# SBUF tiles of a graph kernel laid out in three groups, so that weights and moving operands of TensorE start at chosen distances modulo 512 bytes

## The chip, the cores and the metric

The kernel runs on one core of one Trainium2 chip. The metric is the device time in microseconds of one execution. Before the change it is 678.48 us (median of 3 runs, 678.06 to 678.51).

## The reference

There are 16 independent graphs of 512 nodes with 256 features. For each graph the adjacency becomes a 0/1 matrix H, two hypergraph convolutions with a hidden width of 512 are applied with ReLU and layer norm between them, and a second layer weights each node by a softmax over a score made with the raw adjacency. Cut to what matters:

```python
def hypergraph_conv(x, adj, W, b):
    H = (adj != 0).astype(x.dtype)
    w = adj.reshape(N, -1)[:, :C]                  # first row of adj
    xw = einsum('ncd,hd->nch', x, W)
    Dn = 1 / einsum('nce,ne->nc', H, w)            # 0 where not positive
    Be = 1 / H.sum(axis=1)
    m = Be[:, :, None] * einsum('nce,nch->neh', H, xw)
    return Dn[:, :, None] * einsum('nce,neh->nch', H, m) + b

h = layer_norm(relu(hypergraph_conv(x, adj, W1, b1)), gamma, beta)
x = layernorm(x + hypergraph_conv(h, adj, W2, b2) + x)
q, k = split(x @ Wqk);  v = x @ Wv
w = scale * mask * einsum('bid,bid->bi', q, einsum('bij,bjd->bid', adj, k * mask))
out = layernorm(x + softmax(w)[:, :, None] * v)
```

## The kernel before

The program is written by hand: every engine has its own instruction list, and semaphores order them. One graph ("batch" b) is processed per loop iteration, and the iterations are software-pipelined: iteration i of TensorE's list does the second half of graph i-1, the first half of graph i and the first product of graph i+1. A matrix of 512 rows is held as four blocks of 128 rows, one row of each block per partition.

For accuracy most products use a value split in two float32r parts, called hi and lo, so a product appears as two or three matmuls into the same PSUM bank. Every matmul has its own weight load (the profile shows them on PEld) of 128x128, and streams a moving operand of 256 or 512 columns. In the call `pe.matmul(out, weights, moving)` the second argument is the weights and the third the moving operand; the profile's names give them in the other order, so `bank<-x_hi,H` is moving `x_hi` and weights `H`. The steps of one iteration in TensorE's order, with their line in the profile, matmuls per graph, and columns:

| step | line | matmuls | columns | weights | moving |
|---|---|---|---|---|---|
| m2 (second convolution, edges) | L315 | 32 | 256 | H | gy |
| g (first convolution, nodes) | L334 | 16 | 512 | wide (m1) | HT |
| y2 | L343 | 32 | 256 | HT | wide (m2) |
| z | L359 | 24 | 512 | gy | W1T |
| transposes of x1 and z (float32, against ident) | L369, L378, L382 | 24 | 128 | x1, z | ident |
| kT | L399 | 12 | 512 | MT | x1T |
| v | L410 | 24 | 256 | x1T | Wv |
| S | L428 | 24 | 512 | x1T | kT |
| y1 | L439 | 48 | 256 | wide (rT) | W2T |
| m1 (of the next graph) | L315 | 32 | 256 | H | x_hi, x_lo |

Between these steps VectorE (DVE), ScalarE (ACT) and GpSimd (POOL) read the PSUM banks, split results in hi and lo (lines L615, L834 for `wide`, L633, L841, L659, L1259 for `gy`, L645, L899 for rT in `wide`, L641, L894 for x1T, L649, L909 for kT) and compute the norms and scores. The matmuls of the last graphs stand in another order after the loop (`make_m2(LAST - 1)` on).

All tiles are allocated by `sb(...)` at the top, one behind the other in each partition in the order of the calls, and each start is rounded up to a multiple of 32 bytes. All big tiles are multiples of 512 bytes per partition and all slices that matmuls use start at multiples of 512 bytes in their tile, so a tile's start modulo 512 holds for all its operands. The small per-row tiles (count, Be, Dn, stats and so on: 2 to 96 bytes) shift what comes behind them.

Of the kernel before, what the change touches and what calls it, by code (L numbers as in the profile page):

```python
# [5 lines left out]
P = 128  # L6
F32 = mybir.dt.float32
F32R = mybir.dt.float32r
BF16 = mybir.dt.bfloat16
# [7 lines left out]
def graph_kernel(nc, x, adj, nodemask, W1, b1, gamma, beta, W2, b2, Wqk, Wv, out):  # L17
# [3 lines left out]
    B, N, D = x.shape  # L21
    HID = W1.shape[0]
    NB = N // P
    DB = D // P
    HB = HID // P
    BANK = 512
# [4 lines left out]
    with ExitStack() as ctx:  # L31
        def sb(name, shape, dt=F32):
            return ctx.enter_context(nc.sbuf_tensor(name, shape, dt))
# [9 lines left out]
        w_bank, p_bank = 2, 3  # L43


        adj_raw = [sb(f"adj_raw{q}", [P, NB, N]) for q in range(3)]
        x_raw = [sb(f"x_raw{q}", [P, NB, D]) for q in range(2)]
        row0 = [sb(f"row0_{q}", [P, N]) for q in range(2)]
# [4 lines left out]

        HT_bf = sb("HT_bf", [P, NB, NB, P], BF16)
        HT = [sb(f"HT{q}", [P, NB, N], F32R) for q in range(2)]
        count = [sb(f"count{q}", [P, NB]) for q in range(2)]
        Be = [sb(f"Be{q}", [P, NB]) for q in range(2)]
        Dn = [sb(f"Dn{q}", [P, NB]) for q in range(2)]
        degree, inv_count, inv_degree = sb("degree", [P, NB]), sb("inv_count", [P, NB]), sb("inv_degree", [P, NB])


        x_hi, x_lo = sb("x_hi", [P, NB, D], F32R), sb("x_lo", [P, NB, D], F32R)
        base = sb("base", [P, NB, D])
        wide = sb("wide", [P, 2, NB, N], F32R)
        m1_hi, m1_lo = wide[:, 0, 0:2, :], wide[:, 0, 2:4, :]
        m2_hi, m2_lo = wide[:, 1, 0:2, :], wide[:, 1, 2:4, :]
        rT_hi, rT_lo = wide[:, 0], wide[:, 1]
        gy = sb("gy", [P, 2, 2, BANK], F32R)
        gy_hi, gy_lo = gy[:, 0], gy[:, 1]

        z = sb("z", [P, NB, HID])
        r = sb("r", [P, NB, HID])
# [2 lines left out]
        x1T_hi, x1T_lo = sb("x1T_hi", [P, DB, N], F32R), sb("x1T_lo", [P, DB, N], F32R)  # L75
        kT = sb("kT", [P, DB, N])
        kT_hi, kT_lo = sb("kT_hi", [P, DB, N], F32R), sb("kT_lo", [P, DB, N], F32R)
        v = sb("v", [P, 2, BANK])

        w_row = sb("w_row", [1, N])  # L80

        stats = [sb(f"stats{n}", [P, 4, 6]) for n in range(3)]
        moments = [sb(f"moments{n}", [P, 4, 2]) for n in range(3)]
        varp = [sb(f"varp{n}", [P, 4]) for n in range(3)]
        rstd = [sb(f"rstd{n}", [P, 4]) for n in range(3)]
        shift = [sb(f"shift{n}", [P, 4]) for n in range(3)]
        minus_half, eps_col = sb("minus_half", [P, 4]), sb("eps_col", [P, 4])
        w_sum, w_masked, p_col = sb("w_sum", [P, NB]), sb("w_masked", [P, NB]), sb("p_col", [P, NB])
        w_max, w_bias = sb("w_max", [1, 1]), sb("w_bias", [1, 1])
        exp_sum, exp_inv = sb("exp_sum", [1, 1]), sb("exp_inv", [1, 1])  # L90


        ident, ident_bf, ones = sb("ident", [P, P]), sb("ident_bf", [P, P], BF16), sb("ones", [P, P])
        mask_col = sb("mask_col", [P, B, NB])
        b1_row, b2_row = sb("b1_row", [P, HID]), sb("b2_row", [P, D])
        W1T_hi, W1T_lo = sb("W1T_hi", [P, DB, HID], F32R), sb("W1T_lo", [P, DB, HID], F32R)
        W2T_hi, W2T_lo = sb("W2T_hi", [P, HB, D], F32R), sb("W2T_lo", [P, HB, D], F32R)
        MT_hi, MT_lo = sb("MT_hi", [P, DB, D], F32R), sb("MT_lo", [P, DB, D], F32R)
        Wv_hi, Wv_lo = sb("Wv_hi", [P, DB, D], F32R), sb("Wv_lo", [P, DB, D], F32R)
        w2beta = sb("w2beta", [P, D])  # L100
        W2_parts = sb("W2_parts", [P, DB, 16])
        W2_sum, W2_mean, w2beta_col = sb("W2_sum", [P, DB]), sb("W2_mean", [P, DB]), sb("w2beta_col", [P, DB])

        def cols(k, n=P):
            return slice(k * n, (k + 1) * n)
# [1209 lines left out]
```

How the kernel before makes its waits and increments, by code:

```python
        @block.sync  # L213
# [13 lines left out]
            def store_result(b):  # L227
                sp.wait_ge(result_ready, b + 1)
                sp.wait_ge(result_end_ready, b + 1)
                sp.dma_start(out_dram[b], result[:, :, :]).then_inc(stored, 16)
# [21 lines left out]
            def send_row(b):  # L252
                sp.wait_ge(w_ready, b + 1)
                if b >= 1:
                    sp.wait_ge(p_in, 16 * b)
                sp.dma_start(w_row[0:1, :].rearrange("a (p c) -> a p c", c=NB), w_masked[:, :]).then_inc(w_row_in, 16)
            def send_columns(b):
                sp.wait_ge(p_row_ready, b + 1)
                sp.dma_start(p_col[:, :], w_row[0:1, :].rearrange("a (p c) -> a p c", c=NB)).then_inc(p_in, 16)
            for i in range(B - 1):
                if i >= 2:
                    store_result(i - 2)
                if i + 1 < B:
                    sp.wait_ge(H_bf_ready, NB * (i + 1) + NB)
                    sp.wait_ge(HT_ready, NB * (i + 1))
                    sp.dma_start_transpose(HT_bf[:, :, :, :].rearrange("p c e n -> p (c e) n"),
                                           H_bf[:, :, :].rearrange("p c n -> p (c n)")).then_inc(HT_in, 16)
                if i + 2 < B:
                    sp.wait_ge(degree_ready, NB * i + NB)
                    load_row0(i + 2)
                    sp.wait_ge(x_hi_ready, i + 1)
                    sp.wait_ge(x_lo_ready, i + 1)
                    sp.wait_ge(base_ready, i + 1)
                    load_x(i + 2)
                if i >= 1 and i + 1 < B:
```

## Time and profile before

| what | us |
|---|---|
| median of the runs | 678.48 |
| the profiled execution | 679.15 |
| its span, first to last instruction | 677.1 |
| PE busy in the span | 654.1 (97%) |
| PEld busy | 596.6 (88%) |
| DVE busy | 580.8 (86%) |
| ACT busy | 351.4 (52%) |
| POOL busy | 205.7 (30%) |
| mean granted TensorE clock | 0.991 of full speed |

PE rows are matmuls, PEld rows weight loads that overlap them. The busy time of a matmul includes its way through the array (281 ns for one of 256 columns), so neighbours overlap; the rate is read from the distance of starts, not from the duration. The chain that ended last walks back from the last instruction and gives each piece the time that it adds; a piece such as "PE bank L439 x48" is a run of 48 matmuls on that chain, and its time over 48 is the distance from one to the next.

### The profile page before, as it was taken

The numbers are of one execution on the slowest core, as the hardware profiler recorded it, in microseconds if no ns is written. First come the engines' busy times: TensorE is split into PE (matmuls) and PEld (weight loads), VectorE is DVE, ScalarE is ACT, GpSimd is POOL, SyncE is SP. The second block draws the span as 40 slices with busy tenths as digits, with TensorE's granted clock in tenths as the row PEclk, the third lists the DMA queues.
The fourth block names the chain that finished last, engine by engine and source line by source line (L and its number), as shares of the span: only waits on it lengthen the run. The fifth ranks groups of instructions, "written<-read, shape, count | busy, mean of one in ns | idle before, by whom it ended". The sixth has DMA issues, their size and how long they took to land.

```text
span 677.1 us, 11894 instructions
## 1 busy us (share of the span) xinstructions
PE 654.1 (97%) x4382; PEld 596.6 (88%) x4382; DVE 580.8 (86%) x1561; ACT 351.4 (52%) x683; POOL 205.7 (30%) x183
## 2 busy tenths in 40 slices
PE   8989999999999999999999999999999999999992
PEld 7778998989899899989989898998989899898871
DVE  5877989888898988889898889989888998988586
ACT  5554547555554745556474554647455465645322
POOL 0244133242412324241332423233242323323201
PEclk9989999999999999999999999999999999999997
DMA  8743331242333124232322423232142323101001
GB/s 290 140 124 47 109 74 53 68 114 68 79 98 86 52 63 114 75 78 81 80 74 63 110 79 78 62 104 70 64 98 91 77 52 104 35 1 33 1 1 62
DMA packets 75770, 53.43 MB, mean 79 GB/s; under 512 B 45248, under 2 KB 62528, under 8 KB 75712
## 3 DMA queue, kind: packets, MB, share of 16 engines
q1 hardware_dynamic: 75712, 52.66, 28.9%
q8 instruction: 35, 0.57, 0.4%
q14 instruction: 23, 0.19, 0.1%
HBM read 36.34 MB, written 8.39 MB: 66 GB/s over the span
## 4 chain that ended last, share of the span: by engine, by line
PE 87%; DVE 3%; ACT 2%; POOL 1%; issue 0%; POOLq 0%; ACTq 0%
PE bank L315 17%; PE bank L428 12%; PE bank L439 12%; PE bank L359 12%; PE bank L343 9%; PE bank L334 8%; PE bank L399 6%; PE bank L410 6%; PE bank L378 3%; PE bank L369 2%; PE bank L382 1%; POOL gy L1259 1%; DVE stats L850 1%; ACT HT L600 0%; DVE wide L899 0%
## 5 line engine op out<-in xcount | busy, mean ns | idle before, releaser
L439 PE MATMUL bank<-W2T_hi,wide 128*128 128x256 f32 x512 | 93.5, 281 | 0.0
L623 ACT ACTIVATE r<-z 128x512 f32<-128x512 f32 x64 | 40.4, 631 | 100.0 <-DVE z L846 99.6
L1240 POOL TENSOR_TENSOR varp<-moments,eps_col 128x4 f32<-128x4 f32 x48 | 10.0, 208 | 267.0 <-DVE moments L859 267.0
L359 PE MATMUL bank<-W1T_hi,gy 128*128 128x512 f32 x256 | 83.3, 396 | 1.5 <-ACT gy L633 1.5
L439 PEld LDWEIGHTS bank<-W2T_hi,wide 128*128 128x128 f32 x512 | 79.8, 190 | 1.0 <-issue 0.4
L834 DVE SCALAR_TENSOR_TENSOR wide<-bank,Be,wide 128x256 fp32r<-128x256 f32 x128 | 54.1, 474 | 26.5 <-ACT wide L615 26.5
L615 ACT ACTIVATE wide<-bank,Be 128x256 fp32r<-128x256 f32 x128 | 53.7, 471 | 43.4 <-PE bank L315 41.9
L1259 POOL TENSOR_TENSOR gy<-y,gy 128x512 fp32r<-128x512 f32 x32 | 41.9, 1312 | 100.4 <-ACT gy L659 100.4
L439 PE MATMUL bank<-W2T_lo,wide 128*128 128x256 f32 x256 | 71.9, 281 | 0.0
L315 PE MATMUL bank<-gy,H 128*128 128x256 f32 x512 | 64.0, 284 | 3.2 <-POOL gy L1259 3.2
L315 PEld LDWEIGHTS bank<-gy,H 128*128 128x128 f32 x512 | 62.4, 192 | 3.6 <-issue 3.6
L343 PEld LDWEIGHTS bank<-wide,HT 128*128 128x128 f32 x512 | 61.9, 188 | 2.3 <-DVE wide L834 0.9
L343 PE MATMUL bank<-wide,HT 128*128 128x256 f32 x512 | 62.4, 279 | 0.5 <-DVE wide L834 0.5
L334 PE MATMUL bank<-HT,wide 128*128 128x512 f32 x256 | 62.6, 396 | 0.0
L659 ACT ACTIVATE gy<-y 128x512 fp32r<-128x512 f32 x32 | 20.1, 631 | 81.8 <-DVE y L947 81.8
L315 PE MATMUL bank<-x_hi,H 128*128 128x256 f32 x256 | 60.7, 280 | 1.5 <-issue 1.5
L315 PE MATMUL bank<-x_lo,H 128*128 128x256 f32 x256 | 60.5, 279 | 0.0
L1235 POOL TENSOR_TENSOR x_lo<-x_raw,x_hi 128x1024 fp32r<-128x1024 f32 x15 | 36.0, 2400 | 78.1 <-DVE H_bf L807 49.8
L359 PEld LDWEIGHTS bank<-W1T_hi,gy 128*128 128x128 f32 x256 | 48.1, 188 | 12.8 <-ACT gy L633 1.9
L334 PEld LDWEIGHTS bank<-HT,wide 128*128 128x128 f32 x256 | 46.8, 188 | 10.5 <-DVE wide L834 0.4
L359 PE MATMUL bank<-W1T_lo,gy 128*128 128x512 f32 x128 | 50.6, 396 | 0.0
L1243 POOL TENSOR_TENSOR rstd<-varp,minus_half 128x4 f32<-128x4 f32 x48 | 48.5, 1011 | 3.8
(141 smaller groups left out, 1618.3 us busy)
## 6 DMA issues: line engine op xcount, KB each, us to landing
adj_raw<-in_adj_dram SPq DMA_DIRECT2D x15, 1024.0 KB, 5.6
x_raw<-in_x_dram SPq DMA_DIRECT2D x16, 512.0 KB, 3.9
out_dram<-result SPq DMA_DIRECT2D x15, 512.0 KB, 3.2
row<-in_adj_dram SPq DMA_DIRECT2D x16, 256.0 KB, 4.0
maskrow<-in_nodemask_dram SPq DMA_DIRECT2D x16, 256.0 KB, 3.3
adj_raw<-in_adj_dram SPq DMA_DIRECT2D x4, 256.0 KB, 5.0
y<-in_L_gnn_W_dram SPq DMA_DIRECT2D x1, 512.0 KB, 8.3
v<-in_L_gnn_W_dram SPq DMA_DIRECT2D x1, 512.0 KB, 10.5
```

The source lines that it names most:

```text
L315: last = pe.matmul(bank[banks[k // 2]][:, cols(k % 2, D)], H[b % 2][:, c, cols(k)], part[:, c, :], start=(c == 0 and part is hi), stop=(c ...
L334: last = pe.matmul(bank[g_bank[d]][:, :], blocks_of(part)[:, e, cols(d)], HT[b % 2][:, e, :], start=(e == 0 and part is m1_hi), stop=(e == ...
L343: last = pe.matmul(bank[y2_bank[c // 2]][:, cols(c % 2, D)], HT[b % 2][:, e, cols(c)], blocks_of(part)[:, e, :], start=(e == 0 and part is ...
L359: last = pe.matmul(bank[z_bank[c]][:, :], g[:, d, cols(c)], w[:, d, :], start=(d == 0 and g is gy_hi and w is W1T_hi), stop=(d == DB - 1 a ...
L399: last = pe.matmul(bank[kT_bank[a]][:, :], w[:, d, cols(a)], s[:, d, :], start=(d == 0 and s is x1T_hi and w is MT_hi), stop=(d == DB - 1 ...
L410: last = pe.matmul(bank[v_banks(b)[c // 2]][:, cols(c % 2, D)], s[:, d, cols(c)], w[:, d, :], start=(d == 0 and s is x1T_hi and w is Wv_hi ...
L428: last = pe.matmul(bank[S_banks(b)[c]][:, :], s[:, d, cols(c)], t[:, d, :], start=(d == 0 and s is x1T_hi and t is kT_hi), stop=(d == DB - ...
L439: last = pe.matmul(bank[y1_banks(b)[c // 2]][:, cols(c % 2, D)], s[:, k, cols(c)], w[:, k, :], start=(k == 0 and s is rT_hi and w is W2T_h ...
L615: last = act.activation(m_hi[:, h, cols(k, D)], bank[banks[h]][:, cols(k, D)], ACT.Identity, scale=Be[b % 2][:, 2 * h + k:2 * h + k + 1], ...
L834: last = dve.scalar_tensor_tensor(m_lo[:, h, cols(k, D)], bank[banks[h]][:, cols(k, D)], Be[b % 2][:, 2 * h + k:2 * h + k + 1], m_hi[:, h, ...
L1243: pool.tensor_tensor(rstd[n][:, :], varp[n][:, :], minus_half[:, :], ALU.pow).then_inc(rstd_ready[n], 1)
L1259: pool.tensor_tensor(gy_lo[:, h, :], y1[:, h, :], gy_hi[:, h, :].bitcast(F32), ALU.subtract).then_inc(y1_lo_ready, 1)
```

## The change

The order of the `sb(...)` calls changes and nothing else: no shape, type, operation, wait or instruction order. On every engine the instruction list is the same but for line numbers (the code below the allocations moves down by four lines: L315 becomes L319, L439 becomes L443).

The tiles now stand in three groups: first those that start at 128 modulo 512; then six small tiles (count, Be, Dn: 6 starts of 32 bytes, 192 bytes) and the tiles that start at 320; then six more small tiles (degree to p_col, 192 bytes) and the tiles that start at 0. Starts modulo 512 of the programs as built:

| tile | before | after |
|---|---|---|
| adj_raw, x_raw, H_bf, H, HT | 128 | 128 |
| x1T, kT, z, r, y1, y2, x1, result, v, base | 416 | 128 |
| MT | 352 | 128 |
| x_hi, x_lo, wide, gy | 416 | 320 |
| W1T, Wv | 352 | 320 |
| W2T, ident | 352 | 0 |

From these follow the distances, moving operand minus weights, modulo 512:

| step | columns | before | after |
|---|---|---|---|
| m1, m2 (L315) | 256 | 288 | 192 |
| y2 (L343) | 256 | 288 | 192 |
| v (L410) | 256 | 448 | 192 |
| y1 (L439) | 256 | 448 | 192 |
| g (L334) | 512 | 224 | 320 |
| z (L359) | 512 | 448 | 0 |
| kT (L399) | 512 | 64 | 0 |
| S (L428) | 512 | 0 | 0 |
| transposes | 128 | 448 | 384 |

```diff
         HT_bf = sb("HT_bf", [P, NB, NB, P], BF16)
         HT = [sb(f"HT{q}", [P, NB, N], F32R) for q in range(2)]
-        count = [sb(f"count{q}", [P, NB]) for q in range(2)]
-        Be = [sb(f"Be{q}", [P, NB]) for q in range(2)]
-        Dn = [sb(f"Dn{q}", [P, NB]) for q in range(2)]
-        degree, inv_count, inv_degree = sb("degree", [P, NB]), sb("inv_count", [P, NB]), sb("inv_degree", [P, NB])
-
-
-        x_hi, x_lo = sb("x_hi", [P, NB, D], F32R), sb("x_lo", [P, NB, D], F32R)
         base = sb("base", [P, NB, D])
-        wide = sb("wide", [P, 2, NB, N], F32R)
...
-        gy = sb("gy", [P, 2, 2, BANK], F32R)
-        gy_hi, gy_lo = gy[:, 0], gy[:, 1]
 
         z = sb("z", [P, NB, HID])
         r = sb("r", [P, NB, HID])
...
         kT_hi, kT_lo = sb("kT_hi", [P, DB, N], F32R), sb("kT_lo", [P, DB, N], F32R)
+        MT_hi, MT_lo = sb("MT_hi", [P, DB, D], F32R), sb("MT_lo", [P, DB, D], F32R)
         v = sb("v", [P, 2, BANK])
 
         w_row = sb("w_row", [1, N])
 
+        count = [sb(f"count{q}", [P, NB]) for q in range(2)]
+        Be = [sb(f"Be{q}", [P, NB]) for q in range(2)]
+        Dn = [sb(f"Dn{q}", [P, NB]) for q in range(2)]
+
+
+        x_hi, x_lo = sb("x_hi", [P, NB, D], F32R), sb("x_lo", [P, NB, D], F32R)
+        wide = sb("wide", [P, 2, NB, N], F32R)
...
+        gy = sb("gy", [P, 2, 2, BANK], F32R)
+        gy_hi, gy_lo = gy[:, 0], gy[:, 1]
+        W1T_hi, W1T_lo = sb("W1T_hi", [P, DB, HID], F32R), sb("W1T_lo", [P, DB, HID], F32R)
+        Wv_hi, Wv_lo = sb("Wv_hi", [P, DB, D], F32R), sb("Wv_lo", [P, DB, D], F32R)
+
+        degree, inv_count, inv_degree = sb("degree", [P, NB]), sb("inv_count", [P, NB]), sb("inv_degree", [P, NB])
+        w_sum, w_masked, p_col = sb("w_sum", [P, NB]), sb("w_masked", [P, NB]), sb("p_col", [P, NB])
+
+        W2T_hi, W2T_lo = sb("W2T_hi", [P, HB, D], F32R), sb("W2T_lo", [P, HB, D], F32R)
+        b1_row, b2_row = sb("b1_row", [P, HID]), sb("b2_row", [P, D])
+        w2beta = sb("w2beta", [P, D])
+        ident, ones, ident_bf = sb("ident", [P, P]), sb("ones", [P, P]), sb("ident_bf", [P, P], BF16)
+
+        mask_col = sb("mask_col", [P, B, NB])
...
-        w_sum, w_masked, p_col = sb("w_sum", [P, NB]), sb("w_masked", [P, NB]), sb("p_col", [P, NB])
...
-        ident, ident_bf, ones = sb("ident", [P, P]), sb("ident_bf", [P, P], BF16), sb("ones", [P, P])
-        mask_col = sb("mask_col", [P, B, NB])
-        b1_row, b2_row = sb("b1_row", [P, HID]), sb("b2_row", [P, D])
-        W1T_hi, W1T_lo = sb("W1T_hi", [P, DB, HID], F32R), sb("W1T_lo", [P, DB, HID], F32R)
-        W2T_hi, W2T_lo = sb("W2T_hi", [P, HB, D], F32R), sb("W2T_lo", [P, HB, D], F32R)
-        MT_hi, MT_lo = sb("MT_hi", [P, DB, D], F32R), sb("MT_lo", [P, DB, D], F32R)
-        Wv_hi, Wv_lo = sb("Wv_hi", [P, DB, D], F32R), sb("Wv_lo", [P, DB, D], F32R)
```

## Rows read from the trace of the kernel before

**Rows 1.** Section 4 of the page, the chain that ended last, by engine and line

```profile
PE 87%; DVE 3%; ACT 2%; POOL 1%; issue 0%; POOLq 0%; ACTq 0%
PE bank L315 17%; PE bank L428 12%; PE bank L439 12%; PE bank L359 12%; PE bank L343 9%; PE bank L334 8%; PE bank L399 6%; PE bank L410 6%; PE bank L378 3%; PE bank L369 2%; PE bank L382 1%; POOL gy L1259 1%; DVE stats L850 1%; ACT HT L600 0%; DVE wide L899 0%
```

**Rows 2.** Stretches: us, PE PEld DVE ACT POOL busy, clock, DMA

```profile
60.00:99.78 39.78, 39.78 (x270) 36.45 (x269) 35.47 (x98) 21.61 (x42) 12.90 (x11) 1.00 0.29 81
179.34:219.12 39.78, 39.78 (x270) 36.44 (x269) 35.45 (x98) 21.67 (x42) 12.92 (x11) 1.00 0.29 80
577.40:617.20 39.80, 39.80 (x270) 36.46 (x269) 34.27 (x93) 20.72 (x41) 10.51 (x10) 1.00 0.07 22
```

**Rows 3.** The chain from 297.3 to 337.1 us: start, us, piece

```profile
297.32 5.61 PE bank L359 x24
302.93 0.87 PE bank L369 x8
...
305.55 2.77 PE bank L399 x12
308.32 2.74 PE bank L410 x24
311.06 5.46 PE bank L428 x24
316.51 5.66 PE bank L439 x48
322.17 7.47 PE bank L315 x64
329.63 3.73 PE bank L334 x16
333.37 3.73 PE bank L343 x32
```

**Rows 4.** Matmuls in order of time: start, us, from 308 us

```profile
308.16 0.40 PE L410 MATMUL bank<-Wv_hi,x1T_hi 128*128 128x256 f32 x2
...
308.85 0.39 PE L410 MATMUL bank<-Wv_hi,x1T_hi 128*128 128x256 f32 x2
...
310.89 0.63 PE L428 MATMUL bank<-kT_hi,x1T_hi 128*128 128x512 f32 x2
...
312.27 0.62 PE L428 MATMUL bank<-kT_hi,x1T_hi 128*128 128x512 f32 x2
...
315.90 0.62 PE L428 MATMUL bank<-kT_hi,x1T_lo 128*128 128x512 f32 x2
```

**Rows 5.** The same view: L439 of the last graph, from 627 us

```profile
627.21 0.28 PE L439 MATMUL bank<-W2T_lo,wide 128*128 128x256 f32 x1
...
631.85 0.39 PE L410 MATMUL bank<-Wv_hi,x1T_hi 128*128 128x256 f32 x2
```

**Rows 6.** The same view: neighbours on L315, and their weight loads (PEld)

```profile
322.24 0.28 PE L315 MATMUL bank<-x_hi,H 128*128 128x256 f32 x1
322.36 0.28 PE L315 MATMUL bank<-x_lo,H 128*128 128x256 f32 x1
322.47 0.28 PE L315 MATMUL bank<-x_hi,H 128*128 128x256 f32 x1
...
322.24 0.19 PEld L315 LDWEIGHTS bank<-x_lo,H 128*128 128x128 f32 x1
```

**Rows 7.** Timelines around the transposes: PE, then ACT and DVE ahead of them

```profile
302.76 1.04 PE L369 MATMUL bank<-ident,x 128*128 128x128 f32 x8
304.29 0.38 PE L382 MATMUL bank<-ident,z 128*128 128x128 f32 x2
...
301.54 0.59 ACT L627 ACTIVATE x<-y,shift,rstd 128x256 f32<-128x256 f32 x1
...
301.68 2.07 DVE L846 SCALAR_TENSOR_TENSOR z<-bank,Dn,b_row 128x512 f32<-128x512 f32 x3
```

**Rows 8.** The chain after 626 us, where TensorE is not the bound

```profile
633.09 2.54 POOL gy L1259 x2
650.43 0.67 PE bank L369 x4
```

More of the change, by code:

```diff
@@ L55, in graph_kernel @@
         HT = [sb(f"HT{q}", [P, NB, N], F32R) for q in range(2)]
-        count = [sb(f"count{q}", [P, NB]) for q in range(2)]
-        Be = [sb(f"Be{q}", [P, NB]) for q in range(2)]
-        Dn = [sb(f"Dn{q}", [P, NB]) for q in range(2)]
-        degree, inv_count, inv_degree = sb("degree", [P, NB]), sb("inv_count", [P, NB]), sb("inv_degree", [P, NB])
-        x_hi, x_lo = sb("x_hi", [P, NB, D], F32R), sb("x_lo", [P, NB, D], F32R)
-        base = sb("base", [P, NB, D])
-        wide = sb("wide", [P, 2, NB, N], F32R)
-        m1_hi, m1_lo = wide[:, 0, 0:2, :], wide[:, 0, 2:4, :]
-        m2_hi, m2_lo = wide[:, 1, 0:2, :], wide[:, 1, 2:4, :]
-        rT_hi, rT_lo = wide[:, 0], wide[:, 1]
-        gy = sb("gy", [P, 2, 2, BANK], F32R)
-        gy_hi, gy_lo = gy[:, 0], gy[:, 1]
+        base = sb("base", [P, NB, D])
         z = sb("z", [P, NB, HID])
@@ L77, in graph_kernel @@
         kT_hi, kT_lo = sb("kT_hi", [P, DB, N], F32R), sb("kT_lo", [P, DB, N], F32R)
+        MT_hi, MT_lo = sb("MT_hi", [P, DB, D], F32R), sb("MT_lo", [P, DB, D], F32R)
         v = sb("v", [P, 2, BANK])
         w_row = sb("w_row", [1, N])
+        count = [sb(f"count{q}", [P, NB]) for q in range(2)]
[3 more added lines that the diff above has]
+        wide = sb("wide", [P, 2, NB, N], F32R)
+        m1_hi, m1_lo = wide[:, 0, 0:2, :], wide[:, 0, 2:4, :]
+        m2_hi, m2_lo = wide[:, 1, 0:2, :], wide[:, 1, 2:4, :]
+        rT_hi, rT_lo = wide[:, 0], wide[:, 1]
+        gy = sb("gy", [P, 2, 2, BANK], F32R)
[9 more added lines that the diff above has]
+        mask_col = sb("mask_col", [P, B, NB])
+        W2_parts = sb("W2_parts", [P, DB, 16])
+        W2_sum, W2_mean, w2beta_col = sb("W2_sum", [P, DB]), sb("W2_mean", [P, DB]), sb("w2beta_col", [P, DB])
         stats = [sb(f"stats{n}", [P, 4, 6]) for n in range(3)]
@@ L87, in graph_kernel @@
         minus_half, eps_col = sb("minus_half", [P, 4]), sb("eps_col", [P, 4])
-        w_sum, w_masked, p_col = sb("w_sum", [P, NB]), sb("w_masked", [P, NB]), sb("p_col", [P, NB])
         w_max, w_bias = sb("w_max", [1, 1]), sb("w_bias", [1, 1])
         exp_sum, exp_inv = sb("exp_sum", [1, 1]), sb("exp_inv", [1, 1])
-        ident, ident_bf, ones = sb("ident", [P, P]), sb("ident_bf", [P, P], BF16), sb("ones", [P, P])
-        mask_col = sb("mask_col", [P, B, NB])
-        b1_row, b2_row = sb("b1_row", [P, HID]), sb("b2_row", [P, D])
-        W1T_hi, W1T_lo = sb("W1T_hi", [P, DB, HID], F32R), sb("W1T_lo", [P, DB, HID], F32R)
-        W2T_hi, W2T_lo = sb("W2T_hi", [P, HB, D], F32R), sb("W2T_lo", [P, HB, D], F32R)
-        MT_hi, MT_lo = sb("MT_hi", [P, DB, D], F32R), sb("MT_lo", [P, DB, D], F32R)
-        Wv_hi, Wv_lo = sb("Wv_hi", [P, DB, D], F32R), sb("Wv_lo", [P, DB, D], F32R)
-        w2beta = sb("w2beta", [P, D])
-        W2_parts = sb("W2_parts", [P, DB, 16])
-        W2_sum, W2_mean, w2beta_col = sb("W2_sum", [P, DB]), sb("W2_mean", [P, DB]), sb("w2beta_col", [P, DB])
         def cols(k, n=P):
```

## The prediction, written before the changed kernel ran

> **What bounds the kernel now.** I read the chain of waits first. TensorE's matmuls make up 87% of it, spread over all product lines [rows 1]. Then the busy time by stretch: in each stretch of 39.78 us, one graph, PE is busy for 39.78 us, at the full granted clock, while DVE has 35.5, ACT 21.6 and POOL 12.9 [rows 2]. The chain within one graph shows the same thing piece by piece: eight product steps and the transposes follow each other without a gap and add up to 39.78 us [rows 3]. So from 60 to 617 us, 14 graphs, the time is TensorE's issue rate and nothing else, and a change that moves no instruction can act only through how fast each matmul follows the one before.
>
> That rate is not the same for equal shapes, and this is what the reader is to see. By the chain a matmul of 256 columns takes 7.47/64 = 116.7 ns on L315, 3.73/32 = 116.6 on L343, 5.66/48 = 117.9 on L439, but 2.74/24 = 114.2 on L410. One of 512 columns takes 5.61/24 = 233.8 ns on L359, 3.73/16 = 233.1 on L334, 2.77/12 = 230.8 on L399, but 5.46/24 = 227.5 on L428 [rows 3]. The single starts sharpen the two low values: on L410 18 matmuls go from 308.85 to 310.89 us, 113.3 ns each, and on L428 16 go from 312.27 to 315.90, 226.9 ns each [rows 4], twice the former. I take 113.3 per 256 columns and twice this, 226.7, per 512 columns as the floor of this kind of matmul: nothing in the trace runs steadily below it. What lies above it is lost to something that depends on the step.
>
> The weight load of the next matmul starts together with the current matmul (322.24 us on PEld and on PE) and lasts 0.19 us [rows 6]. Both operands are read from SBUF at the same time, so their relative addresses are a possible cause. The distances modulo 512 before fit this in part: S, with distance 0, is at the floor; z (448) and g (224) lose 6 to 7 ns, kT (64) about 4. Of 256 columns, distance 288 (m1, m2, y2) loses 3.4 ns; distance 448 loses 4.6 on L439 but, once past its first matmuls, nothing on L410. And L439 itself, same code and same distance, runs at (631.85 - 627.21)/41 = 113.2 ns in the last graph, where another step stands ahead of it [rows 5]. So the distance does not fix the loss alone: at 448 two rates keep themselves up, and the way in selects one.
>
> **The change part by part.** Nothing is added or removed: the count of instructions, DMAs and waits is the same, and the sum is over changed rates, per graph.
> - z, distance 448 to 0. S shows what 0 gives for 512 columns: 24 x 226.7 = 5.44 us against 5.61, gains 0.17 us.
> - kT, 64 to 0: 12 x 226.7 = 2.72 against 2.77, gains 0.05.
> - S keeps 0: nothing.
> - m1 and m2, 288 to 192: at the floor 64 x 113.3 = 7.25 against 7.47, 0.22. y2 likewise 3.63 against 3.73, 0.10. y1, 448 to 192: 5.44 against 5.66, 0.22. v, 448 to 192: 2.72 against 2.74, 0.02.
> - g, 224 to 320: no row has 320. Bounds: the floor (3.63, gains 0.10) and twice the 120 ns found below (16 x 0.240 = 3.84, loses 0.11). I take zero, since today's rate lies between them.
> - The transposes run at 0.87/8 = 109 ns for 128 float32 columns, which is 0.9 ns a column against 0.44 at the floor, a stream at half the speed; I expect nothing from 448 to 384.
>
> No step of before has distance 192, so the 256-column terms have bounds only: 113.3 ns from below and 120 ns from above (two neighbours on L315 are 0.12 us apart, others 0.11) [rows 6]. Per graph that is +0.56 us lost (168 x 0.120 = 20.16 against 7.47 + 3.73 + 2.74 + 5.66 = 19.60) to 0.56 gained. I take the floor, for this reason: today's distances of m1, m2, y2 (288) and g (224) are the only ones that are 32 modulo 64, and they are never at the floor over a block; every step seen at the floor has a distance that is a multiple of 64, as all have after the change. That is thin, since y1 at 448 has it too and loses.
>
> The sum at these values is 0.17 + 0.05 + 0.22 + 0.10 + 0.22 + 0.02 = 0.78 us per graph. A block needs some matmuls to fall into its rate: the first six of L410 take 308.85 - 308.16 = 0.69 us where 0.68 would do, the first six of L428 1.38 us where 1.36 would do [rows 4]. For six changed blocks I take off 0.10 us. That leaves 0.68. With 14 full graphs and about one more, spread over the start and the last graphs (which spend most of their chain on other engines [rows 8]), 15 x 0.68 = 10.2 us.
>
> Do the other engines let this through? The tightest covers: x1 is ready at 301.54 + 0.59 = 302.13 us and its transposes start at 302.76; z's last block is ready at 303.75 and L382 starts at 304.29 [rows 7]. Both come from chains of fixed length that begin at y2's end, behind a z that gets 0.17 us shorter. The covers of 0.63 and 0.54 us shrink to about 0.4. Were they gone, the 0.17 of z would be lost and the rest kept. DVE has 4.3 us of room per graph against 0.7 that it gives up. ACT's and DVE's own tiles move too; since they are off the path, I cost this at nothing.
>
> The profiled execution took 679.15 us, 0.67 over the median of 678.48. 679.15 - 10.2 = 669.0, as a median 668.3. I forecast 668.3.
>
> The TensorE page of the Trainium skill (TensorE: Matmul & The Clock Gate, "Step-by-step: what each phase is for") says the engine has two independent SBUF read ports, and that loading the next weights takes no read bandwidth from the running matmul. The trace differs from what this suggests: 227 and 233 ns for the same shape with the same load beside it. Going by the page the sum is zero, which is the second rival's time.
>
> **The rivals.**
> - *Half of it.* The 512-column steps go to the floor (0.22 us), but of the 256-column steps the larger ones stay above the floor as y1 does at 448. With 117 ns on all: 168 x 0.117 = 19.66, 0.06 lost. Net 0.16 per graph, 2.4 us: 676.1. If m1 and m2 alone stay, 0.56 - 0.1, 6.9 us: 671.6. The middle is 673.9. For it: two rates at one distance [rows 3, 5]. Against: nothing for 192 in particular.
> - *No effect of the address.* The rates come from the order of operands and the banks written, not from SBUF addresses; then 678.5. For it: L439 at 117.9 and 113.2 with the same addresses [rows 3, 5]. Against: six steps sort well by distance.
> - *Slower.* Distance 192 is a bad one for 256 columns: the moving stream and the load meet more often, and each of the 168 matmuls per graph takes 120 ns. That loses 0.56, z and kT give back 0.22, so 0.34 x 15 = 5.1 us more: 683.6. It decides from a mean of 118.0 ns over the 256-column steps on ((19.60 + 0.22)/168). For it: L439 is at 117.9 already, and single spaces of 0.12 occur. Against: all four lines would have to sit at the worst value seen.
>
> **How the numbers follow.** Forecast 0.48, half of it 0.22, no effect 0.10, slower 0.20. The forecast's own range is 664.5 (g at the floor, no entry losses: 0.88 x 15 = 13.2) to 671. For 8 in 10 I take 664 to 680: it holds the forecast, the half and the unchanged case and the mild part of slower. This measurement tells about 0.2%, 1.4 us, from no change. Faster by more than that: the forecast and nearly all of the half, 0.70. Same: 0.11. Slower: 0.19.
>
> **What would show it.** In the chain of one graph L359 x24 at 5.44 and L399 x12 at 2.72 would show the 512-column step right; L315 x64 at 7.25, L343 x32 at 3.63 and L439 x48 at 5.44 the 256-column step (under the new line numbers, four higher); L334 x16 tells what 320 costs. The period would be 39.1 us. A period of 39.78 makes the address theory wrong, one that is longer with L439 or L315 above 118 ns makes the choice of 192 wrong. Gaps on PE ahead of the transposes would mean that a cover went.

## The result

The changed kernel takes 676.04 us (median of 7 runs, 675.69 to 678.03) against 678.48 (7 runs, 677.44 to 679.19): ratio 0.997, 95% interval 0.9958 to 0.9981. It is faster, by 2.4 us where 10.2 were forecast. The sign and the range held; the size did not.

The busy times and the windows of the changed kernel (us, then busy PE, PEld, DVE, ACT, POOL, the granted clock, DMA share and GB/s) answer to [rows 2]:

```profile
PE 651.1 (97%) x4382; PEld 596.3 (88%) x4382; DVE 580.9 (86%) x1561; ACT 350.1 (52%) x683; POOL 206.8 (31%) x183
...
60.00:99.70 39.70, 39.70 (x270) 36.53 (x269) 35.52 (x96) 21.59 (x43) 12.96 (x12) 1.00 0.31 78
```

PE is still busy without a gap, and the period of a graph fell from 39.78 to 39.70 us. The chain of the changed kernel within one graph (start, us, piece) shows where, against [rows 3]:

```profile
302.90 2.77 PE bank L403 x12
305.67 2.83 PE bank L414 x24
308.50 5.44 PE bank L432 x24
313.94 5.65 PE bank L443 x48
319.59 7.54 PE bank L319 x64
327.13 3.73 PE bank L338 x16
330.86 3.65 PE bank L347 x32
334.51 5.47 PE bank L363 x24
```

| step | before, us | after, us | forecast |
|---|---|---|---|
| kT | 2.77 | 2.77 | 2.72 |
| v | 2.74 | 2.83 | 2.72 |
| S | 5.46 | 5.44 | 5.46 |
| y1 | 5.66 | 5.65 | 5.44 |
| m1, m2 | 7.47 | 7.54 | 7.25 |
| g | 3.73 | 3.73 | 3.73 |
| y2 | 3.73 | 3.65 | 3.63 |
| z | 5.61 | 5.47 | 5.44 |

z and y2 gained 0.22 us together, v and m lost 0.16, and y1, the largest hope beside m, did not move. Over 14 graphs the 0.08 us make 1.1 us. The first graph brings 0.4 more (its z starts at 20.13 us in place of 20.55); that is not shown to be the change's, as over the ten kernels of this document this start lies anywhere from 20.03 to 20.55.

The two profiled spans differ by 3.2 us, more than that. Most of the rest is not the change: the profiled execution of before ran a stretch near 48 us with the granted clock at 0.56, so in part at the lower of the two levels (1.2 GHz), after PE had waited 2.21 us for POOL; there 32 matmuls of L315 take 5.37 us from first start to next step (45.64 to 51.01 us), against 3.84 for the same 32 in the changed kernel (45.23 to 49.07). The windows of before are these:

```profile
36.00:52.00 16.00, 12.65 (x89) 12.12 (x88) 10.78 (x29) 9.53 (x20) 5.36 (x5) 0.89 0.38 115
47.50:50.50 3.00, 3.00 (x17) 3.00 (x17) 2.22 (x6) 1.78 (x3) 0.00 (x0) 0.56 0.01 3
```

The changed kernel has the same wait there (2.22 us) but the window at the full clock:

```profile
36.00:52.00 16.00, 12.47 (x92) 11.59 (x92) 11.42 (x31) 10.18 (x21) 4.99 (x5) 1.00 0.40 115
```

This stretch comes and goes with the same code: the changed kernel's own part of the trace is at 1.00 there in the runs probe, chain and chain3 below, and in part at the lower level in chain2. It also explains most of the spread of 2 to 3 us among the runs of one kernel. Of ten profiled executions the three with the stretch have a mean granted clock of 0.990 or 0.991 over the whole execution, the seven without 0.992 to 0.994. Sorted by that clock, the 64 runs of before recorded beside the experiments have a median of 677.7 us (33 at 0.992 or more) and of 679.2 (31 below), the changed kernel 675.95 (5) and 677.7 (2). At equal clock the change is thus worth 1.5 to 1.7 us, and the medians of 2.4 apart hold a part that is the clock's. The period of a graph, which repeats to 0.01 us within most of the profiles, is compared below beside the medians.

### The profile page after: what moved, and what is told of

It is laid out like the page before. It is cut to its first block, busy times and chain, and to the rows that moved or that the text cites. A ratio compares the mean times of both kernels' runs of the same rounds, so it can differ in the third digit from the quotient of the medians.

```text
span 673.9 us, 11894 instructions
## 1 busy us (share of the span) xinstructions
PE 651.1 (97%) x4382; PEld 596.3 (88%) x4382; DVE 580.9 (86%) x1561; ACT 350.1 (52%) x683; POOL 206.8 (31%) x183
## 4 chain that ended last, share of the span: by engine, by line
PE 87%; DVE 3%; ACT 2%; POOL 1%; issue 0%; POOLq 0%; ACTq 0%
PE bank L319 17%; PE bank L432 12%; PE bank L443 12%; PE bank L363 11%; PE bank L347 9%; PE bank L338 8%; PE bank L414 6%; PE bank L403 6%; PE bank L382 3%; PE bank L373 2%; PE bank L386 1%; POOL gy L1263 1%; DVE stats L854 1%; ACT HT L604 0%; DVE wide L903 0%
## 5 line engine op out<-in xcount | busy, mean ns | idle before, releaser
L443 PE MATMUL bank<-W2T_hi,wide 128*128 128x256 f32 x512 | 93.7, 281 | 0.0
L363 PE MATMUL bank<-W1T_hi,gy 128*128 128x512 f32 x256 | 81.7, 390 | 1.5 <-ACT gy L637 1.5
L443 PEld LDWEIGHTS bank<-W2T_hi,wide 128*128 128x128 f32 x512 | 79.9, 190 | 1.1 <-issue 0.4
L443 PE MATMUL bank<-W2T_lo,wide 128*128 128x256 f32 x256 | 71.9, 281 | 0.0
L319 PE MATMUL bank<-gy,H 128*128 128x256 f32 x512 | 62.9, 281 | 3.1 <-POOL gy L1263 3.1
L319 PEld LDWEIGHTS bank<-gy,H 128*128 128x128 f32 x512 | 61.3, 189 | 3.4 <-issue 3.4
L319 PE MATMUL bank<-x_hi,H 128*128 128x256 f32 x256 | 61.0, 281 | 1.6 <-issue 1.6
L319 PE MATMUL bank<-x_lo,H 128*128 128x256 f32 x256 | 60.9, 281 | 0.0
L319 PEld LDWEIGHTS bank<-x_hi,H 128*128 128x128 f32 x256 | 48.4, 189 | 2.0 <-issue 2.0
```

What stands on the lines that cost most here:

```text
L319: last = pe.matmul(bank[banks[k // 2]][:, cols(k % 2, D)], H[b % 2][:, c, cols(k)], part[:, c, :], start=(c == 0 and part is hi), stop=(c ...
L363: last = pe.matmul(bank[z_bank[c]][:, :], g[:, d, cols(c)], w[:, d, :], start=(d == 0 and g is gy_hi and w is W1T_hi), stop=(d == DB - 1 a ...
L443: last = pe.matmul(bank[y1_banks(b)[c // 2]][:, cols(c % 2, D)], s[:, k, cols(c)], w[:, k, :], start=(k == 0 and s is rT_hi and w is W2T_h ...
```

## The experiments

All change only starts of tiles, or add a test stream of matmuls behind the end of the kernel. Theory A: at one distance TensorE can hold more than one rate, and what stands ahead of a step selects it. Theory B: the distance of a step sets its rate, and something else in the kernel, such as the other engines' SBUF traffic, made the exceptions.

### Every distance measured by itself (probe)

```diff
             last_p_to_columns()
+            ww = wide[:, :, :, :].rearrange("p b a n -> p (b a n)")
+            def stream(cols_, gap, n, w0=0):
+                for j in range(n):
+                    w = w0 // 4 + P * (j % 4)
+                    m = 2048 + w0 // 4 + gap // 4 + (cols_ * (j % 3))
+                    pe.matmul(bank[0][:, 0:cols_], ww[:, w:w + P], ww[:, m:m + cols_], start=True, stop=True)
+            for gap in range(0, 512, 32):
+                warm(2)
+                stream(256, gap, 32)
...
```

> The changed kernel with a test stream of TensorE behind its end (its own result is as before; its total time means nothing): float32r matmuls with weights and moving operand from the tile wide, 16 distances (0 to 480 in steps of 32) times four sweeps: 32 matmuls of 256 columns entered from two float32 matmuls; 16 of 512 columns entered likewise; 32 of 256 columns entered from 8 of 512 columns at distance 0; 32 of 256 columns entered from float32 matmuls with both operands 32 bytes further on. Theory A (two rates at one distance, the entry selects): at 192 both 113.3 and 117.8 ns appear, depending on the sweep, and other distances show more than one rate as well. Theory B (the distance alone sets the rate, and something else in the kernel, such as ACT and DVE traffic, holds L443, L319 and L414 at 117.8): each distance has one rate in all sweeps of its size, 192 gives 113.3.

The matmuls of this kernel from 684 us are the first sweep at distances 64 and 96, then at 192; at 845.82 us the third sweep at 192, entered from 8 matmuls of 512 columns:

```profile
684.01 3.88 PE L598 MATMUL bank<-wide 128*128 128x256 f32 x32
687.72 0.61 PE L516 MATMUL bank<-ident 128*128 128x128 f32 x4
688.09 4.09 PE L598 MATMUL bank<-wide 128*128 128x256 f32 x32
692.01 0.61 PE L516 MATMUL bank<-ident 128*128 128x128 f32 x4
...
700.81 3.89 PE L598 MATMUL bank<-wide 128*128 128x256 f32 x32
...
845.82 5.85 PE L598 MATMUL bank<-wide 128*128 128x512 f32 x40
851.50 0.61 PE L516 MATMUL bank<-ident 128*128 128x128 f32 x4
```

The same 32 matmuls take 3.71 us from their start to the next block at distance 64 and 3.92 at 96. The table has the mean space of starts in the second half of each block, in ns. Distances that differ by 256 gave the same to 0.4 ns, so they stand in one row (256 columns: sweep 1, from float32 matmuls; sweep 3, from 512-column matmuls; sweep 4, both operands 32 bytes further).

| distance mod 256 | sweep 1 | sweep 3 | sweep 4 | 512 columns |
|---|---|---|---|---|
| 0 | 120.0 | 120.0 | 120.0 | 227.2 |
| 32 | 117.7 | 116.7 | 116.7 | 233.0 |
| 64 | 113.3 | 117.8 | 113.3 | 229.3 |
| 96 | 119.9 | 120.3 | 120.3 | 233.9 |
| 128 | 118.7 | 118.7 | 118.7 | 232.3 |
| 160 | 117.3 | 118.7 | 117.3 | 234.1 |
| 192 | 113.3 | 117.8 | 117.7 | 233.3 |
| 224 | 118.5 | 118.5 | 118.3 | 233.6 |

Two facts follow. The distance counts modulo 256, so y1 and v at 448 before and at 192 after have the same distance: the change did nothing for them. And at 64 and 192 both 113.3 and 117.8 exist, with no other engine at work. Sweeps 1 and 3 differ in the way in alone, so it selects. That is theory A. Sweep 4 is entered as sweep 1 is, but with both operands 32 bytes further on, away from those of the float32 matmuls ahead: at 192 that alone gave 117.7 for 113.3, at 64 nothing.

### All tiles at one start (alike)

```diff
-(three groups, small tiles between them)
+(all big tiles in a row, all starting at 128 modulo 512, small tiles behind them)
```

> All big tiles start at 128 modulo 512, so every step has distance 0. Theory A: the 512-column steps z, kT, S run at 226.7 ns as S does now, g too (16 x 226.7 = 3.63 us against 3.73); of the 256-column steps those that enter well run at 113.3, the others at 117 to 118. No run shows the rates of 0 for 256 columns in a block. If 0 had only the floor, the period would be 39.70 - 0.10 (g) - 0.29 (m1, m2) - 0.21 (y1) - 0.11 (v) - 0.05 (kT) = 38.9 us and the time 664. If 0 locks at 117.8 throughout: 39.8 and 677. Theory B: one rate in all four 256-column lines.

Measured: 682.39 us (4 runs), ratio 1.0071, 1.0056 to 1.0086: slower than before. Its chain:

```profile
308.31 2.87 PE bank L404 x24
311.19 5.47 PE bank L422 x24
316.65 5.75 PE bank L433 x48
322.41 7.68 PE bank L309 x64
330.09 3.65 PE bank L328 x16
333.74 3.83 PE bank L337 x32
```

All four 256-column steps are at 120 ns (7.68/64, 5.75/48), as distance 0 in the table, and g at 3.65/16 = 228 ns as S. The best distance for 512 columns is the worst for 256, so distance 0 for both is no way out. My two cases for the period, 38.9 and 39.8, both missed: it is 40.1, since I had 117.8 as the upper rate, and theory A's split into two rates did not show at this distance.

### One part alone (only512, only256)

```diff
 only512: x, wide, gy, W1T at 416, W2T at 352, Wv at 64, MT, x1T, kT at 128 (z, kT, S at 0; the rest as before)
 only256: x, wide, gy, Wv at 320, W2T at 0, W1T at 256, MT at 64 (256 columns and g as after; z, kT as before)
```

> One part alone: z and kT at distance 0 as in the changed kernel, all 256-column steps and g at the distances of before (288, 448, 224). Both theories: z falls to 5.47 us (0.14 less), kT stays near 2.77, the 256-column steps stay at 7.47, 3.73, 5.66, 2.74; period 39.64, median 676.4 or, with the 1.6 us that the changed kernel gains ahead of 58 us, 674.8. If that early gain belongs to the 256-column part, it is not here.

> The other part alone: all 256-column steps at 192 and g at 320 as in the changed kernel, z at 448 and kT at 64 as before. If rates depend on the distance and the entry, z is back at 5.61 us and m2, y2 may enter another rate, since another block stands ahead; period 39.84 where nothing else changes, median 679. Theory B: L319 at 117.8, L347 at 113.9 as in the changed kernel, whatever z does.

only512: 676.63 us (10 runs), ratio 0.9981 (0.9969 to 0.9992), period 39.69. only256: 678.18 (10 runs), 0.9997 (0.9987 to 1.0007), period 39.75. The chain of only512:

```profile
302.73 2.75 PE bank L396 x12
305.48 2.83 PE bank L407 x24
308.31 5.45 PE bank L425 x24
...
334.35 5.45 PE bank L356 x24
```

and of only256:

```profile
303.62 2.77 PE bank L397 x12
306.39 2.74 PE bank L408 x24
...
314.58 5.65 PE bank L437 x48
320.23 7.54 PE bank L313 x64
...
331.50 3.65 PE bank L341 x32
335.15 5.59 PE bank L357 x24
```

z behaves as forecast, 5.45 with distance 0 and 5.59 with 448. The surprise is v. In only512 its distance is the 448 of before, and yet it is at 2.83 us; in only256 it is the 192 of after, and it is at 2.74. What v follows is kT ahead of it: kT at 0 gives 2.83, kT at 64 gives 2.74. The expectation for only512 had v at 2.74 and was wrong there. Its 676.4 us for a start without the early gain is near the 676.6 measured, but by luck: the period is 39.69 and not 39.64, and the early gain that it speaks of is the stretch at the lower clock in the profile of before, which no layout owns. For only256 the expectation had 39.84 and 679, and v at 2.74 was not in it. The parts give -0.09 and -0.03 us in the period, the two together -0.08: they do not simply add up, since v loses 0.09 once in only512 and once in the changed kernel and z depends by 0.02 on what stands ahead of it.

### kT back at 64 (kt64)

```diff
-MT at 128
+MT at 64
```

> The changed kernel with one distance taken back: MT at 64, so kT at 64 as before; all others as in the changed kernel. Theory (two rates at one distance, the block ahead selects): v re-enters 113.3 ns after kT at 64 (24 x 4.5 = 0.1 us per graph less), kT stays near 2.85 us, y1 and m stay at 117.8 behind S at 226.7; period 39.70 - 0.09 = 39.61, median 1.3 to 1.6 us under the changed kernel, 674.5. Rival (v at distance 192 was slowed by something else of the new layout than by what stands ahead): v stays at 2.85 us and the time at 676.

Measured: period 39.62, 0.08 under the changed kernel, and v is back at 2.74 us:

```profile
302.62 2.77 PE bank L396 x12
305.39 2.74 PE bank L407 x24
```

The median is 676.3 (8 runs), ratio 0.9966 (0.9953 to 0.9978), which cannot be told from the changed kernel's 0.997 and is not the 674.5 expected. Five of these eight runs have a mean clock of 0.990 or less, only two of the changed kernel's seven are below 0.992. At equal clock kt64 is at 675.03 (3 runs) against 675.95, and at 676.35 (5) against 677.7, so 0.9 to 1.4 us faster where 14 x 0.08 are 1.1. The theory held for v.

### Whole graphs without the other engines (chain, chain2)

```diff
+            def graph(kT_, v_, S_, y1_, m_, g_, y2_, z_, before_y1="", before_m="", before_v=""):
+                for j in range(24):
+                    pe.transpose(bank[6 + j % 2][:, 0:P], ident[:, :], ident[:, :])
+                stream(512, kT_, 12)
+                extra(before_v)
+                stream(256, v_, 24)
...
+                stream(512, z_, 24)
```

> The changed kernel with a test stream behind its end (total time means nothing): 16 sets of distances, each twice the whole TensorE order of one graph (24 float32 transposes, kT 12 x 512, v 24 x 256, S 24 x 512, y1 48 x 256, m 64 x 256, g 16 x 512, y2 32 x 256, z 24 x 512) without any other engine at work. Theory: the first set (distances of before) gives v near 113.5 and y1 at 117.8, the second (of the changed kernel) v, y1 and m at 117.8 and y2 at 113.5, as in the kernels, since the rates come from TensorE's own two streams; among the sets with another S (32, 64, 128, 192), or with a short matmul or a transpose put ahead of y1, some bring y1 and m to 113.3, which is worth 0.5 us per graph. Rival (the other engines' SBUF traffic takes part): the two known sets come out otherwise here than in the kernels.

> A test stream as before, 15 sets of distances with kT 64, v 192, S 128, so that y1 and m run at 113.3 ns: six sets vary g and y2 (which are bound to be each other's negative), the others y1, m, S (96, 160, 224) and z. Expected by the first streams: y1 and m at 113.3 wherever both are 64 or 192; y2 after g at 229 at 117.8; if some pair of g and y2 gives 233 and 113.3, it is the better by 0.07 us per graph. y2 at 0 modulo 256 would be 120, at 128 118.7.

In the streams (mean space in ns, second round) the set of before came out at v 117.8, S 228.5, y1 117.8, m 116.7, g 233.4, y2 116.7, z 233.0, and that of the changed kernel at v, y1, m, y2 117.8, g 229.0, z 228.0. So most steps agree with the kernels, but v of before (114), and y2 (114) and g (233) of the changed kernel, do not. In every later set of these streams v stayed at 117.8 behind kT at 64 too, against what kt64 had just shown in the kernel. With S at 32, 128 or 192 y1 and m came to 113.3 to 113.6, at the price of 233 in S; with S at 0 and one float32 transpose ahead of y1, y1 115.4 and m 113.3, total 39.38; with a 32-column matmul there, y1 119.5. In chain2, with S at 128, g at 192 and y2 at 64 gave 233.0 and 113.4; S at 160 and 224 left y1 at 117.8. The expectation that y1 and m run at 113.3 wherever both are at 64 or 192 failed: y1 at 64 ran at 117.8, with m at 192 behind it at 113.4, so a step does not just take over the rate of the one ahead.

### S moved, y1 and m untouched (s192, s128)

```diff
-kT_hi, kT_lo at 128
+kT_hi, kT_lo at 320 (s192) or at 256 (s128)
```

> The run with kT at 64, with one more distance moved: kT_hi and kT_lo at 320, so S at 192 instead of 0. If the distance alone set the rate this is a pure loss: S at 233.3 instead of 227 ns, 24 x 6.5 = 0.16 us per graph, period 39.62 + 0.16 = 39.78, as before the change. If the block ahead selects the rate: y1 and m, unchanged themselves, fall from 117.8 to 113.3 (0.21 and 0.29 us less), g to 229 (0.07 less), y2 rises from 113.9 to 117.8 (0.12 more); period 39.62 + 0.16 - 0.21 - 0.29 - 0.07 + 0.12 = 39.33, 0.37 under the changed kernel, median 671.

> The same with kT_hi and kT_lo at 256, S at 128. In the test stream 128 was 0.02 us better per graph than 192, with S at 233.0 and y1 at once at 113.3: period 39.31, median 671. If the distance alone set the rate: 39.62 + 24 x 6 = 0.14, 39.76.

The chain of s192:

```profile
304.79 2.74 PE bank L407 x24
307.53 5.59 PE bank L425 x24
313.12 5.46 PE bank L436 x48
318.58 7.54 PE bank L312 x64
```

and of s128:

```profile
310.55 5.60 PE bank L426 x24
316.15 5.66 PE bank L437 x48
321.81 7.54 PE bank L313 x64
```

s192: y1 fell from 5.65 to 5.46 us although its own operands did not move, which its distance cannot explain. But m1, in the same distance, was back at 117.8 from its first matmuls. s128: neither moved. Periods 39.57 and 39.72 where 39.33 and 39.31 were expected; medians 676.41 (ratio 0.9966, 0.9954 to 0.9978) and 677.84 (0.9989, 0.9977 to 1.0002). The runs do not separate s192 from kt64 even at equal clock (674.48 against 675.03 at 0.992 or more, 676.67 against 676.35 below). In my stream y1 and m had both come out well, so the stream lacked something that the kernel has.

What it lacked, by the next run, is the seam. While the last matmul of a step streams, the first weights of the next step load, and these are in another tile. In the stream that pair had the old step's distance; in the kernel y1's last moving operand (W2T, 0) meets H (128): distance 128 modulo 256.

### The stream with seams (chain3)

```diff
+            def graph(H_, HT_, x_, gy_, wide_, W1T_, W2T_, MT_, x1T_, kT_, Wv_):
...
+                stream(512, x1T_, kT_, 24)
+                stream(256, wide_, W2T_, 48)
+                stream(256, H_, x_, 32)
+                stream(256, H_, gy_, 32)
+                stream(512, wide_, HT_, 16)
+                stream(256, HT_, wide_, 32)
+                stream(512, gy_, W1T_, 24)
```

> A test stream behind the end as before, but every tile keeps one start modulo 512 through a whole graph, so that the distance at the seam of two steps (the last moving operand of one against the first weights of the next) is also that of a layout. 7 known layouts, then 13 new ones. Theory (the seam counts, since the next weights load while the last matmul of the step ahead streams): the known ones come out as in their kernels, by line: before v 113.5, y1 117.8, m 116.7; changed kernel v, y1, m 117.8, y2 113.9; the one with S at 192 and kT at 320: y1 113.8, m 117.8 (seam W2T to H at 128); the one with kT at 256: y1 117.8. New layouts with H and wide at 0, x, gy, W1T, W2T at 192, HT at 64, which have the seam y1 to m at 192: m at 113.3 wherever y1 is; with S at 0 and one of the seams S to y1 (0, 64, 128, 192) y1 at 113.3, period under 39.3 us. Rival (the seams do not matter, another engine's traffic ended the good rate of m in the kernel): the layout with S at 192 and kT at 320 gives m at 113.3 here, as in the first streams.

The second round of the layout of before, from its first transpose to the first of the next layout, 754.96 - 715.20 = 39.76 us:

```profile
715.20 2.78 PE L602 MATMUL bank<-ident 128*128 128x128 f32 x24
717.74 37.38 PE L598 MATMUL bank<-wide 128*128 128x512 f32 x244
754.96 0.71 PE L602 MATMUL bank<-ident 128*128 128x128 f32 x5
```

| layout | period in its kernel | total in the stream |
|---|---|---|
| before | 39.78 | 39.76 |
| changed | 39.70 | 39.69 |
| only512 | 39.69 | 39.69 |
| kt64 | 39.62 | 39.61 |
| s192 | 39.57 | 39.56 |
| s128 | 39.72 | 39.71 |
| alike | 40.10 | 40.10 |

All seven agree to 0.02 us, and step by step too: v 114.4 for before, y2 114.0 for the changed kernel, y1 113.8 and m 117.8 for s192. A stream in which TensorE works alone tells the kernel's rates; theory B and the rival with other engines' traffic fall. All operands of its products lie inside the tile wide, so each layout stood 320 bytes further on than in its kernel: a common shift by 320 changed nothing, and what counts is the differences between the tiles. Of the 13 new layouts (seam y1 to m at 192) all six with S at 0, at seams 0, 64, 128 and 192, kept y1 and m at 117.8, where the expectation had hoped for one under 39.3. This stream differs from chain in one more thing, new weights for every matmul of m and y2, so the plainest test of the seam lies within it, at S 192: four layouts with the same distances in every step, and the seams 0, 128 and 192 from S to y1 gave 113 (39.22 or 39.23 us), 64 gave 117.8 (39.69). With S at 64 both seams tried, 0 and 192, gave 113 at 229.6 in S: 39.15 and 39.14 us. HT moved so that y2 is at 64 gave y2 117.8.

### The layout as a kernel (best, best_s0)

```diff
+H at 128, wide at 128, HT at 192, x, gy, W1T, W2T at 320, x1T at 256, kT_hi and kT_lo at 320, MT at 192, Wv at 448
 best_s0: the same but x1T at 320, MT at 256, Wv at 0 (S at 0)
```

> The layout X with S at 64 as a kernel (only the starts of tiles differ; H 128, wide 128, HT 192, x, gy, W1T, W2T 320, x1T 256, kT_hi and kT_lo 320, MT 192, Wv 448): distances m 192, y2 192 modulo 256, g 64, y1 192, v 192, z 0, kT 64, S 64, seam S to y1 192, seam y1 to m 192. If TensorE's two streams alone set the rates, the kernel follows the test stream: S 229.6, y1 113.4, m 113.3, g 229.7, y2 114.2, z 228, period 39.14 us; 14 graphs times 0.56 less than the changed kernel (39.70) and about 0.5 us at either end, 8.3 us under it: median 668. If other engines' traffic or waits take part, the period stays above 39.4 and the time above 672; PE might then wait for DVE or ACT, which would show as gaps ahead of the transposes.

> The same seams (S to y1 192, y1 to m 192) and the same distances but S at 0 instead of 64 (x1T 320, MT 256, Wv 0). S itself gets faster, 227.2 instead of 229.6 ns. If the distance of a step alone sets its rate, this is the faster one by 24 x 2.4 = 0.06 us per graph. If the block ahead selects the rate of the next: y1 and m at 117.8, period 39.57, 0.43 more than with S at 64: median 674.3, 6 us above.

best: 668.4 us (4 runs, 668.06 to 669.92) against 678.9, ratio 0.9855, 0.9836 to 0.9874. Its windows and chain:

```profile
100.00:139.12 39.12, 39.12 (x269) 35.94 (x268) 35.47 (x97) 21.58 (x43) 12.95 (x11) 1.00 0.30 82
...
302.57 2.75 PE bank L408 x24
305.31 5.51 PE bank L426 x24
310.82 5.45 PE bank L437 x48
316.27 7.25 PE bank L313 x64
323.52 3.68 PE bank L332 x16
327.20 3.65 PE bank L341 x32
330.85 5.47 PE bank L357 x24
```

The period is 39.13 us, 39.14 in the stream. y1 and m are at 5.45 and 7.25, their floor; DVE's 35.5 us per graph still fit beside PE. best_s0, with S at the faster distance 0, is at 675.66 (5 runs), ratio 0.9957, 0.9944 to 0.9969, period 39.55:

```profile
309.17 5.45 PE bank L426 x24
314.62 5.66 PE bank L437 x48
320.28 7.54 PE bank L313 x64
```

S gains 0.06 and y1 and m lose 0.50, with their own distances, seams and code the same as in best. The period of best_s0 is near the expected 39.57, its median 1.4 us over the expected 674.3: all five runs have a mean clock of 0.990 or 0.991, three of the four of best 0.992. At equal clock the pair is 5.7 us apart (675.66 and 669.92), 14 x 0.42 = 5.9. This pair shows the selection most plainly, and the layout best beats the changed kernel by some 7 us (ratios 0.9855 and 0.997 against before).

## Why the prediction was right or wrong

- The bound: right. PE has no gap, its period alone moved, and the covers held: no wait appeared ahead of the transposes.
- z at distance 0: right, 0.14 us measured for 0.17. The 0.03 are the first five matmuls, entered from y2 (232, 236, 228, 233, 231 ns).
- S: right, within 0.02. g: its row stayed at 3.73, as taken.
- y2 at the floor: right, 0.08 for 0.10.
- kT: missed. I gave 0.05, it gained nothing. Its 12 matmuls hardly settle into 227: behind the first space they scatter from 224 to 236 ns, and only the last two are there.
- m1 and m2: missed, -0.07 in place of +0.22. 117.8 is the higher rate of distance 192, taken over from y1.
- y1: missed, 0.01 in place of 0.22. v: missed, -0.09 in place of +0.02.
- The entry losses: 0.10 per graph was taken off for six blocks; z shows one of 0.03 and y2 one of 0.02; m, y1 and v fell short by their rates.
- A slip of the sum: the forecast's own range ends at 678.48 - 13.2 = 665.3, not at 664.5. Nothing else hangs on it.

The step that failed is "I take the floor" for the four 256-column steps, 0.56 us of the 0.78. They gave -0.07 together (m -0.07, y1 0.01, v -0.09, y2 0.08); y2 alone reached the floor. Its reason, a distance that is a multiple of 64, separated what the rows had shown but was not the cause: [rows 3] had y1 off the floor at such a distance, and I noted it and went on. Two things were wrong in it. I read the distance modulo 512; the probe shows 256, and then y1 and v were not changed at all, a forecast of zero for both. And I had written that at 448 two rates keep themselves up and the way in selects one, yet priced the new layout by distances alone and never asked what stands ahead of y1, m1 and v. Asked that way, y1 still stands behind S at 227 and so stays, m1 stands behind y1, and v behind a kT that was changed, which was the one to fear. That would not have given every step, since the seams select too, and the prediction had no row on them.

The first rival, 117 ns on all 256-column steps with the 512-column gain kept, gave 676.1 us; measured were 676.04. Its mechanism is the one that was found, though y2 was at the floor, kT gained nothing and v had not been expected to lose. That the number agrees is luck: the rival had 0.16 us per graph, the period gave half of it, 1.1 us in all, and the granted clock of the runs made up much of the rest. Its chance of 0.22 was too little beside a forecast that rested on a reason called thin. The rival of no effect falls by "alike", which changes addresses alone and loses 0.7%. The slower rival named 120 ns as a rate that exists: it does, at distance 0, not at 192. The bound on the 256-column steps, 113.3 to 120, held in all kernels.

The Trainium skill ("TensorE: Matmul & The Clock Gate", "Step-by-step: what each phase is for") has the load of the next weights take no read bandwidth from the running matmul. For this kernel's float32r operands the load is not free of effect: in the probe, with the same load beside it, the same matmul took 113.3 to 120.3 ns as the distance between the two addresses changed. Whether bandwidth is what is lost, no run here shows.

What stays open is what in the array or in SBUF makes a rate, and why a step settles into one. The runs show which neighbours select which rate in the layouts tried; there is no rule that gives the rate of a new order without running it. Steps finer than 32 bytes and other operand types were not tried. Why the granted clock falls behind the 2.2 us wait in some executions only is open too.

## What to carry to other kernels

Where PE has no gaps, compare the spaces of starts of equal shapes: a spread of some per cent between steps is worth a look at the start addresses of weights and moving operands. Price such a layout by the whole order of steps, seams included, since the rate of a step can depend on the one ahead; a stream of the same matmuls behind the kernel's end, several layouts in one run, told the period to 0.02 us. When a rule fits the rows but for one, the odd row is the one to explain before the rule is used. And where medians differ by less than 2 us, look at the mean granted clock of the runs before giving the difference to the change.

## What the runs showed of the hardware

- float32r matmuls of 256 columns with a 128-column load each run at 113.3 to 120.3 ns, of 512 columns at 227 to 234, depending on the distance of moving operand and weights modulo 256 bytes (probe).
- For 256 columns distances 64 and 192 have two rates, 113.3 and 117.8 ns, that hold over more than 100 matmuls (y1 and m in best and best_s0); distance 0 is the best for 512 columns (227) and, with 96, the worst for 256 (120).
- A step's rate can depend on the step ahead and on the single pair at the seam: in best, S at 64 in place of 0 made the 112 matmuls behind it 4.5 ns faster each; in chain3, with S at 192, the seam at 64 in place of 0, 128 or 192 made them as much slower.
- Other engines' traffic did not change these rates: seven layouts ran the same to 0.02 us per graph with and without it, and at starts 320 bytes further on.
- Behind a PE wait of 2.2 us the granted clock fell to the lower level in some executions of the same code and not in others; 32 matmuls then took 5.37 us in place of 3.84.
